# Placement stage: piece products two turns behind in the same stage, turned pieces in the products' order, parts of group 0 laid out on ScalarE

**Trace summary.** The page is one execution under the profiler, slowest core; times in us unless marked ns, Lnnn a source line. Parts: engine busy times, 40 slices in busy tenths (PEclk is TensorE's granted clock), DMA queues, the critical chain, the costliest instruction groups (busy, mean ns, idle before and its releaser), DMA issues.

```text
span 2243.8 us, 51876 instructions
## 1 busy us (share of the span) xinstructions
PE 2076.3 (93%) x14224; PEld 1397.8 (62%) x14225; DVE 1759.5 (78%) x4311; ACT 1641.5 (73%) x3373; POOL 1182.5 (53%) x917
## 2 busy tenths in 40 slices
PE   5868777768999999999999999999999999999996
PEld 4746555556666666666666666666666666445553
DVE  8657555556888888888888888888888887888886
ACT  3847555557888888888888888888888887666663
POOL 0057777777766666665666666666666644100000
PEclk7669999889999999999999999999999999999998
DMA  9975555558798988898998888898999988998886
GB/s 385 423 244 101 96 99 96 98 95 152 148 181 178 179 166 179 170 180 177 182 182 171 179 173 176 171 176 176 180 179 175 187 153 158 199 189 188 194 192 147
DMA packets 399455, 396.90 MB, mean 177 GB/s; under 512 B 262586, under 2 KB 342006, under 8 KB 393208
## 3 DMA queue, kind: packets, MB, share of 16 engines
q0 software_dynamic: 91200, 157.34, 41.7%
q1 hardware_dynamic: 305636, 238.11, 41.2%
q10 hardware_dynamic: 2516, 0.14, 0.1%
HBM read 185.88 MB, written 156.97 MB: 153 GB/s over the span
## 4 chain that ended last, share of the span: by engine, by line
PE 77%; issue 7%; DMA 6%; POOL 4%; DVE 3%; ACT 3%; POOLq 0%; DVEq 0%; ACTq 0%; SPq 0%
PE bank L1509 33%; PE bank L1456 9%; PE bank L1475 9%; PE bank L1548 6%; PE bank L1523 6%; PE bank L1492 4%; DMA agg<-summed,scatter_idx 4%; PE bank L1438 3%; PE bank L1532 3%; POOL agg L673 2%; POOL xg L657 2%; PE bank L1449 1%; PE bank L1467 1%; DMA a_lo<-row_lo 1%; PE bank L1347 1%
## 5 line engine op out<-in xcount | busy, mean ns | idle before, releaser
L673 POOL DMA_INDIRECT agg<-summed,scatter_idx x400 | 656.4, 1641 | 505.7 <-ACT summed L745 285.2
L1509 PE MATMUL bank<-a_hi,ihT 128*128 128x512 f16 x2400 | 713.8, 379 | 1.7 <-DMA a_lo<-row_lo 1.2
L657 POOL DMA_INDIRECT xg<-in_x,src_ring x384 | 414.2, 1079 | 120.8 <-issue 119.9
L1509 PE MATMUL bank<-a_lo,ihT 128*128 128x512 f16 x1200 | 454.8, 379 | 0.0
L1509 PEld LDWEIGHTS bank<-a_hi,ihT 128*128 128x128 f16 x2400 | 234.4, 98 | 211.9 <-issue 1.4
L1475 PE MATMUL bank<-relT,h_hi 128*128 x1600 | 326.2, 278 | 0.0
L1456 PE MATMUL bank<-s_hi,relT 128*128 128x256 f16 x1600 | 299.8, 282 | 0.0
L681 POOL DMA_DIRECT2D y<-in_x x100 | 133.2, 1332 | 297.7 <-DVE y L1231 287.3
L1456 PE MATMUL bank<-s_lo,relT 128*128 128x256 f16 x800 | 226.2, 283 | 0.0
L1099 DVE SCALAR_TENSOR_TENSOR s_lo<-bank,s_hi 128x512 f16<-128x512 f32 x200 | 136.6, 683 | 111.9 <-ACT s_hi L751 111.9
L1106 DVE SCALAR_TENSOR_TENSOR h_lo<-bank,h_hi 128x512 f16<-128x512 f32 x200 | 137.5, 687 | 110.5 <-ACT h_hi L772 110.5
(11 more groups left out here) (200 smaller groups left out, 4619.6 us busy)
## 6 DMA issues: line engine op xcount, KB each, us to landing
agg_in<-agg SPq DMA_DIRECT2D x100, 512.0 KB, 7.8
y<-in_x POOLq DMA_DIRECT2D x100, 512.0 KB, 9.2
out<-y SPq DMA_DIRECT2D x100, 512.0 KB
agg<-zeros SPq DMA_DIRECT2D x24, 2112.0 KB, 16.0
dst_ring<-dst_rows SPq DMA_DIRECT2D x200, 128.0 KB
agg<-summed,scatter_idx POOLq DMA_INDIRECT x400
xg<-in_x,src_ring POOLq DMA_INDIRECT x384, 5.1
src_ring<-src_slot SPq DMA_DIRECT2D x192, 1.0 KB
```

What stands on the lines that cost most here:

```text
L657: nc.gpsimd.indirect_dma_start(out=xg[:, k.slot(8), t, :], out_offset=None, in_=x[:, :], in_offset=bass.IndirectOffsetOnAxis(ap=rows[:, t: ...
L673: nc.gpsimd.indirect_dma_start(out=agg[:, :], out_offset=bass.IndirectOffsetOnAxis(ap=scatter_idx[:, k.slot(8), t:t + 1], axis=0), in_=sum ...
L1509: last = nc.tensor.matmul(N_C[c % 2][:, 0:UNIT], lhs, rhs, start=i == 0, stop=i == len(todo) - 1)
```

**Starting point.**

| what | before |
|---|---|
| time, median of 3 | 2246.85 us (2246.82 to 2250.77) |
| profiled execution: its own time / its span | 2245.49 us / 2243.8 us |
| TensorE busy in the span | 2076.3 us (93%) |
| VectorE / ScalarE / GpSimd busy | 1759.5 (78%) / 1641.5 (73%) / 1182.5 us (53%) |
| mean granted TensorE clock | 0.96 |
| first placement product to last piece product | 37.8 to 121.7 us of the span |

**Computes.**

```python
h = jnp.maximum(_layernorm(x, axis=-1), 0.0)              # x: 50000 x 256
S = h[src]                                                # 50000 edges
msgs = jnp.zeros_like(S)
for r in range(2):                                        # relation of each edge
    h1 = relu(S @ W_rel[r].T + b_rel[r])
    msgs = jnp.where((rel == r)[:, None], relu(h1 @ W_rel[r].T + b_rel[r]), msgs)
agg = jax.ops.segment_sum(msgs, dst, num_segments=50000)
i, f, g, o = jnp.split(agg @ W_ih.T + b_ih + b_hh, 4, axis=-1)
hn = sigmoid(o) * tanh(sigmoid(i) * tanh(g))
x = relu(hn @ W1.T + b1)
x = relu(x @ W2.T + b2)
out = x_in + (x @ W3.T + b3)                              # x_in: the x passed in
```

**Modification.** In the kernel before, the loop over stages has 6 rounds: columns of group i, turns of group i-1, piece products of group i-2. In the changed kernel it has 5: the piece products of group i-1 stand in the same round as its turns, each two turns behind, and what is left of them comes after the next round's first columns (or, for the last group, after the loop). The pieces are turned in the order window, part, as the products take them. The semaphore piece_done counts windows instead of batches. VectorE makes hot_tile of group i in round i after the lanes of batch 8; before, it was in round i+1 after those of batch 4. For group 0 ScalarE too spreads the parts (three copies), and VectorE makes two batches of lanes ahead of the product win_parts; before, VectorE read the parts by a broadcast with a stride.

```diff
--- before.py
+++ after.py
@@ -708,18 +708,20 @@
             def turn_copy(i, g):
                 act.wait_ge(turn_done, i * TURNS + g + 1)
 
-                wait_from(act, piece_done, (i - 1) * BATCHES)
+                wait_from(act, piece_done, (i - 1) * WINDOWS)
                 nc.scalar.copy(turned_parts[:, i % 2, g * 4:(g + 1) * 4, :].rearrange("p w l -> p (w l)"),
                                E_TURN[g % 2][0:GROUP, :]).then_inc(turn_out, 1)
 
             def spread_parts(i, n):
                 act.wait_ge(parts_ready, 1)
 
-                act.wait_ge(win_ready, i)
+                wait_from(act, win_ready, i)
                 nc.scalar.copy(parts_beside[:, :, n, :],
                                parts16[:, n, i * GROUP:(i + 1) * GROUP].unsqueeze(2).to_broadcast([ROWS, GROUP, WINDOWS])
                                ).then_inc(parts_beside_ready, 1)
 
+            for n in range(PARTS):
+                spread_parts(0, n)
             for i in range(COL_GROUPS + 1):
                 for b in range(BATCHES):
                     if i < COL_GROUPS:
@@ -729,7 +731,7 @@
                     if i:
                         for g in range(b * TURNS // BATCHES, (b + 1) * TURNS // BATCHES):
                             turn_copy(i - 1, g)
-            act.wait_ge(piece_done, COL_GROUPS * BATCHES + 1)
+            act.wait_ge(piece_done, COL_GROUPS * WINDOWS + 1)
             nc.scalar.copy(mixed[:, :], E_PLACE[1][:, 0:TILES]).then_inc(mixed_ready, 1)
             for g, (_, targets) in enumerate(GROUPS):
                 act.wait_ge(w_turned, g + 1)
@@ -980,15 +982,13 @@
                                                 win16[:, cols].unsqueeze(2).to_broadcast([ROWS, GROUP, WINDOWS]),
                                                 ALU.is_equal))
 
+            def parts_of(i):
+
                 wait_from(dve, cols_done, (i - 1) * BATCHES)
-                all_parts = [ROWS, GROUP, PARTS, WINDOWS]
-                if i == 0:
-                    parts = parts16[:, :, cols].rearrange("p n c -> p c n").unsqueeze(3).to_broadcast(all_parts)
-                else:
-                    dve.wait_ge(parts_beside_ready, i * PARTS)
-                    parts = parts_beside[:, :, :, :]
-                nc.vector.tensor_tensor(win_parts[:, i % 2, :, :, :], hot_win[:, :, :].unsqueeze(2).to_broadcast(all_parts),
-                                        parts, ALU.mult).then_inc(win_ready, 1)
+                dve.wait_ge(parts_beside_ready, (i + 1) * PARTS)
+                nc.vector.tensor_tensor(win_parts[:, i % 2, :, :, :],
+                                        hot_win[:, :, :].unsqueeze(2).to_broadcast([ROWS, GROUP, PARTS, WINDOWS]),
+                                        parts_beside[:, :, :, :], ALU.mult).then_inc(win_ready, 1)
 
             def lanes(n):
 
@@ -999,15 +999,19 @@
 
             def tiles(i):
 
-                wait_from(dve, piece_done, (i - 1) * BATCHES)
+                wait_from(dve, piece_done, (i - 1) * WINDOWS)
                 for w in range(WINDOWS):
                     last = nc.vector.tensor_scalar(hot_tile[:, i % 2, w, :], iota_span[:, :],
                                                    win_tile[:, i, w // 2, w % 2:w % 2 + 1], None, ALU.is_equal)
                 last.then_inc(tile_ready, 1)
 
             windows(0)
+            lanes(0)
+            lanes(1)
+            parts_of(0)
             for b in range(BATCHES):
-                lanes(b)
+                if b >= 2:
+                    lanes(b)
                 if b == 3:
 
                     chained(nc.vector.tensor_tensor(first_i[:, :, :], E_SUM[:, 256:256 + COL_GROUPS * CLASSES].rearrange(
@@ -1029,14 +1033,17 @@
                                                         [GROUP, COL_GROUPS, CLASSES, 2]), ALU.subtract))
                 if b == 7:
                     windows(1)
+                    parts_of(1)
+                if b == 8:
+                    tiles(0)
             for i in range(1, COL_GROUPS):
                 for b in range(BATCHES):
                     lanes(i * BATCHES + b)
-                    if b == 4:
-                        tiles(i - 1)
                     if b == 7 and i + 1 < COL_GROUPS:
                         windows(i + 1)
-            tiles(COL_GROUPS - 1)
+                        parts_of(i + 1)
+                    if b == 8:
+                        tiles(i)
 
 
             alternate = nc.vector.tensor_scalar(flips[:, 0, :], pair_start[:, :], base_s[0:1, QUARTERS - 1, 0:1], None, ALU.is_ge)
@@ -1343,8 +1350,9 @@
 
                 pe.wait_ge(cols_out, (i + 1) * BATCHES)
                 wait_from(pe, turn_out, i * TURNS + g - 1)
-                for w in range(4):
-                    last = nc.tensor.matmul(E_TURN[g % 2][0:GROUP, w * P:(w + 1) * P], col_parts[:, i % 2, g * 4 + w, :],
+                for m in range(4):
+                    w, n = divmod(g * 4 + m, PARTS)
+                    last = nc.tensor.matmul(E_TURN[g % 2][0:GROUP, m * P:(m + 1) * P], col_parts[:, i % 2, n * WINDOWS + w, :],
                                             ident16[:, :], start=True, stop=True)
                 last.then_inc(turn_done, 1)
 
@@ -1365,35 +1373,44 @@
                     last = nc.tensor.matmul(E_PLACE[n][:, :], no16[:, 0:P], no16[:, :], start=start, stop=not start)
                 return last
 
-            def piece(i, b, at_tile):
-
-                if b == 0:
-                    pe.wait_ge(turn_out, (i + 1) * TURNS)
+            def pieces(i, lo, hi, at_tile):
+
+                if lo == 0:
                     pe.wait_ge(tile_ready, i + 1)
-                for w in range(b * WINDOWS // BATCHES, (b + 1) * WINDOWS // BATCHES):
+                for w in range(lo, hi):
+                    pe.wait_ge(turn_out, i * TURNS + turns_of(w + 1))
                     for n in range(PARTS):
                         last = nc.tensor.matmul(E_PLACE[n][:, bass.ds(at_tile[w // 2], SPAN)],
-                                                turned_parts[:, i % 2, n * WINDOWS + w, :], hot_tile[:, i % 2, w, :],
+                                                turned_parts[:, i % 2, w * PARTS + n, :], hot_tile[:, i % 2, w, :],
                                                 start=False, stop=False)
-                last.then_inc(piece_done, 1)
+                    last.then_inc(piece_done, 1)
+
+            def turns_of(w):
+                return (w * PARTS + 3) // 4
+
+            def turned(turns):
+                return max(turns, 0) * 4 // PARTS
 
             pe.wait_ge(rank_read, CLASSES)
             clear(True)
-            for i in range(COL_GROUPS + 2):
+            for i in range(COL_GROUPS + 1):
                 if i == 1:
                     pe.wait_ge(sums_read, 1)
                     pe.wait_ge(first_ready, 1)
-                at_tile = []
+                rest, at_tile, placed = (placed, at_tile) if i >= 2 else None, [], 0
                 for b in range(BATCHES):
                     if i < COL_GROUPS:
                         columns(i * BATCHES + b)
-                    if i >= 2:
-                        at_tile += first_tiles(i - 2, len(at_tile), ((b + 1) * WINDOWS // BATCHES + 1) // 2)
-                    if 1 <= i <= COL_GROUPS:
+                    if rest and b == 0:
+                        pieces(i - 2, rest[0], WINDOWS, rest[1])
+                    if i >= 1:
+                        at_tile += first_tiles(i - 1, len(at_tile), ((b + 1) * WINDOWS // BATCHES + 1) // 2)
                         for g in turns_beside(b):
                             turn(i - 1, g)
-                    if i >= 2:
-                        piece(i - 2, b, at_tile)
+                        ready = turned(turns_beside(b).stop - 2)
+                        pieces(i - 1, placed, ready, at_tile)
+                        placed = ready
+            pieces(COL_GROUPS - 1, placed, WINDOWS, at_tile)
             clear(False).then_inc(piece_done, 1)
             pe.wait_ge(dst_slots_ready, 1)
             for q in range(COL_GROUPS):
```

**Predicted.** The chain of waits runs through the placement, whose end releases the first gather. Its sum, -8.8 + 1.2 + 2.6 - 1.2, is about 6.2 us earlier; less 1.4 for zeroing leaves 4.8: 2242.0 us, range 2237.5 to 2247.5.

**Outcome.** Run time stayed within half a per cent, down by 0.19%.

The changed kernel takes 2242.89 us, median of 22 runs (2238.00 to 2248.15); the kernel before, in 22 runs as well, 2247.06 us (2244.49 to 2251.30). The ratio is 0.9981, 95% interval 0.9974 to 0.9989: 4.2 us or 0.19% faster, 2.5 to 5.8 us by the interval. That is just inside the band of 0.2% to which I gave a chance of 0.44, and not in the one beyond it (0.49). The profiled executions have spans of 2239.8 and 2243.8 us.

A forecast was written before the change was run, and what follows sets the result against it.

The forecast's parts named there:

- the band of 0.2%: Whole kernel's time: within 0.2% of before, chance 0.44; faster by over 0.2% had 0.49, slower by over 0.2% 0.07.
- The removed stage: End of the placement, 111.7 to 121.7 us: only piece products; all but a 1.2 us tail goes, 8.8 us off the path.
- The tile one-hots: Stage 0, where VectorE sets the pace: 16 one-hots of group 0 move in between its lanes, costing 2.6 us.
- The group 0 part: Group 0: product of 5.16 us becomes 2.66 us after three ScalarE copies; two lanes beside them, VectorE 1.2 us ahead.
- The 48 products more in the stage of group 1: Stage 1 of the placement: 48 more piece products there were put at 1.2 us lost.
- 6.2: Placement's end: the sum of four terms, about 6.2 us earlier.
- The 1.4 us that I took off for the zeroing: After the placement: earlier gathers meet more of the zeroing of agg, and target rows queue; 1.4 us of gain lost.
- only shifted: Pairs and units, beyond the placement and gathers: they only shift, with no further gain or loss.

**Why the prediction was right, and where its sum was not.**

I forecast 2242.0 us with 2237.5 to 2247.5 as the range, and 2242.9 us came: 4.2 us faster, where 4.8 were forecast. The main cause of the outcome is the one that I named, the removed last stage: from the start of the last two turns to the clearing products behind the pieces it took 11.75 us before and takes 2.53 us now, though the granted clock was lower there (0.51 against 0.65). With the merged loop alone (without the group 0 part) the kernel started these clearing products 2.54 us earlier and took 2245.4 us against 2247.9 us, a difference in time whose interval just reaches none. But two terms of the sum were wrong, one too hopeful by 2.3 us and one too cautious by 1.4 us. That they nearly cancelled, and the total came out within 0.9 us, is luck.

- The removed stage, 8.8 us off the path. Right: 9.2 us. I named a tail of nine products; 18 follow the last two turns, without a gap ahead of them. What I did not see is what the stage was made of. In a kernel that issued each group's 48 products in one lump, the last 48 took 3.5 us; in the kernel before they took 9.9 us at much the same clock (0.62 against 0.63), in batches that each stood behind a load of the tile offset, with 0.5 to 0.7 us of idle TensorE ahead. The Trainium skill, in "DMA: Bandwidth & Descriptors", section "Latency and other measured facts", gives a tensor_load a floor of about 600 ns; the idle times here, 0.47 to 0.72 us, lie around that figure, but no row shows how long a load itself takes, or that these loads are such ones.
- The tile one-hots (the comparisons that make hot_tile) moved into VectorE's pace in stage 0, the stage of group 0's columns, 2.6 us. Right: 2.57 us on VectorE, and TensorE stood 2.46 us for the lanes behind them.
- The group 0 part, 1.2 us gained. About right: with it alone the first turn started 0.86 us earlier and the clearing products 1.35 us earlier (0.61 us of that in a stretch with a higher clock), and 1.50 us separate the first turns of the changed kernel and of one without it. Its total, 2247.4 against 2247.9 us, is inside the noise.
- The 48 products more in the stage of group 1, 1.2 us lost. This is the step that failed, as the whole price of the merged rounds: it measured 3.5 us. From the first turn of one group to that of the next it took 15.59, 17.24 and 14.53 us before and takes 18.57, 17.72 and 15.30 us now, and the last stretch of turns went from 10.76 to 10.05 us. So most of it, 3.0 us, is where I looked for it. I took that stage for 17.0 us, the length of the window in which I had counted its busy time; from its first columns to the next group's it took 15.1 us, and the stage that had such products already 17.65 us, so the trace gave more room for a loss than I saw. The products themselves cost 0.92 us there: leaving them out shortened the stretch from group 0's first turn to its last two from 15.38 to 14.46 us; before the change it was 13.64 us, at the same clock.
- What I left out altogether in that step is that merging makes a group's last products wait for its own last turns. From the start of a group's last two turns to the next group's first turn it took 1.95, 1.61 and 1.41 us before and takes 3.19, 3.16 and 3.00 us now, 4.4 us in all. In the kernel without group 0's products, which counts them one by one in their place, the first of the three was still 3.15 us. The nine left-over products of a group, the last six of which need ScalarE's last copy, hold up all that stands behind them in TensorE's program: first a register load, then the next group's turn. At the third such place the six products start 1.64 us after the last two turns and take 0.57 us, and 0.79 us of idle time with the load in it follow: 3.00 us. Moving the load ahead of the left-over products took 1.45 us out of the three places and started the clearing products 1.5 us earlier. Putting the turn ahead of them as well took another 1.25 us out and put 1.33 us back between the first and the last turns, so it gained nothing. Against the 4.4 us, the time between first and last turns became 0.86 us shorter over the four groups, of which the clock can be a part (the third of them took 12.30 us at 1.00 against 13.12 us at 0.87). So the placement's end came 4.1 us earlier, not 6.2.
- The 1.4 us that I took off for the zeroing. Wrong: no such loss shows. The gather on the chain took 7.71 us in a stretch with the DMA engines at 1.02, against 8.11 us at 0.91. src_slot came 4.74 us earlier, the first statistics of gathered rows 5.2 us (130.62 against 135.82), the first product that sums equal targets 4.8 us (154.9 against 159.7). That the gather was even shorter can be chance: over eight versions with issues from 124.7 to 130.3 us it took 7.7 to 8.5 us without a trend (8.22 us for the earliest, 8.52 us for one at 128.3 us). Some of the gain was lost later: the first gate product came 4.2 us earlier (528.5 against 532.7), the last 4.0 us. Between them the kernel only shifted, as forecast. Whether those 0.6 us in the pairs' part are a cost or one execution's chance is open.

The clock played a part that is none of the change's. The clearing products took 1.46 us at a granted clock of 0.50, the lower level of 1.2 GHz, in the kernel that had the load and the next turn ahead of the left-over products, and 0.82 us at 1.00, the 2.4 GHz, in the changed kernel, after the same 2.5 us of full TensorE at 0.50 and 0.51. So 0.65 of the 4.74 us by which src_slot came earlier are that. The Trainium skill, "TensorE: Matmul & The Clock Gate", section "What's actually happening", names these two levels and says that which of them a stretch gets depends on how busy the engine was before; the two levels are in the trace, and the moment at which the clock rose differed between executions of nearly the same work.

**What to carry to other kernels.**

When a pipeline's lag is cut so that its last stage vanishes, count two things apart: the tail that goes (here 9.2 us once) and what each remaining round pays at its seam, where a group's last pieces now wait for its own last copies (here 1.2 to 1.6 us at each of three seams). Where one engine's program waits for the newest data, look at what stands behind that wait. Here it paid to put the register load ahead of it (1.5 us at the end of the placement); to put the next turn ahead of it too brought nothing, so check the marks behind the seam, since a wait that is moved can come back there. Take the length of a stage from its own first instruction to the next stage's, and not from the window in which its busy time was counted (17.0 us for a stage of 15.1). And before removing a stage, look at what fills it: 48 products that took 3.5 us in one lump took 9.9 us with small loads between them.

**What the runs showed that was not expected.**

- One kernel, otherwise that of the change, issued 48 products back to back in 3.52 us; in eight small batches with a register load ahead of each, the kernel before took 9.9 us for its last 48, at much the same clock (0.63 and 0.62).
- A gather issued 4.7 us earlier, under the full traffic of the zeroing (DMA share 1.02), took no longer: 7.71 against 8.11 us. Over eight versions it took 7.7 to 8.5 us, with no trend over when it was issued.
- A wait is named after what ended last: 1.54 us of idle TensorE, put down to a copy of column products, stood where the program also waits for a turn's copy and loads a register. With the load moved ahead, the idle time there (0.74 us in the changed kernel) shrank to 0.24 us.
